# Tokens stage written out without its loop, with ranks, gate turn and gate broadcast rearranged

## The chip, the cores and the metric

One Trainium2 chip, one core. The metric is the device time of the whole program in microseconds (us), as the median of several runs. A trace of one execution is taken besides; its times and spans are quoted below.

## The reference

Input `x` is (4, 2048, 256). It is layer-normed; the sum of `x`, a helical attention over 16 heads and a mixture-of-experts layer is the output. What matters for the edited part is the mixture:

```python
shared = silu(X @ sW1 + sb1) @ sW2 + sb2
activation = sqrt(softplus(X @ routing_W.T + expert_bias))      # 8 experts
top_vals, top_idx = top_k(activation, 2)
combine = sum(one_hot(top_idx, 8) * top_vals[..., None], axis=-2)
hdn = silu(einsum('nd,edh->enh', Xf, rW1) + rb1[:, None, :])
y = einsum('enh,ehd->end', hdn, rW2) + rb2[:, None, :]
routed = einsum('ne,end->nd', combine, y)
```

All products are in float32; the kernel splits each operand of TensorE into a rounded high part and a low rest and adds three products.

## The kernel before

Three functions run one after the other: `tokens` (layer norm, the projections q, k, v, the router and the mixture), `attention`, and `project` (output projection and final sum). Each works through DRAM scratch tensors: `QS` and `KS` (q and k, high and low parts), `VS`, `PART` (x plus the mixture), `GS` (the gates of one tile, 8 rows of 512).

`tokens` works on 16 tiles of 512 tokens, four to a batch. The function `batch(b, first, last)` is written once for each engine. Batches 0 and 3 are straight code; batches 1 and 2 are one hardware loop on each engine (`Fori(1, B - 1)`, two turns). Engines are ordered by semaphores alone, and each engine and SyncE's DMA queue run strictly in the order of the code.

One tile `t` on each engine:

- **TensorE** (L349 is the helper `exact`, six products in a row): `project_qk(0)`, `project_qk(1)`, four sub-tiles of v and router logits in two PSUM banks (sub-tile 2 waits until VectorE has taken sub-tile 0), `project_qk(2)`, `project_qk(3)`; then the second layer of tile t-1 in four quarters `s` of 28 products each (L365 bias, L374, L375, L378 for the nine experts), with `turn_gate(t)` (L356, the gates turned by matmuls with the identity) behind the bias of the fourth quarter; then the first layer of tile t for experts e = 0 to 8 (0 is the shared one), with the transposes of the next tile's x after e = 4.
- **VectorE**: `take_vr` (L476, L478) out of PSUM; the router chain up to softplus (L553 to L568) with three `low_hid` of tile t-1 between; `low_qk(0)` and `low_qk(1)` (L468); then it waits for GpSimd's root `active` and ranks the experts with five instructions on 128x256 (L581 to L586), makes the gates (L589, three), `low_qk(2)`, `low_qk(3)`, the means of the next x (L447 to L452), `take_y` (L484), `split_gate` (L489, L491), `normalise` (L458), `take_y`, `low_hid(0)` (L502), `weigh_hid` 1 to 3 (L498, hidden layer times broadcast gate), `low_xt` (L464), and for e = 4 to 8 `weigh_hid(e)` and `low_hid(e - 3)`.
- **ScalarE**: rounding of q and k (L274), exp and ln of the router (L301, L303) with a table load on either side, `copy_gate_t` (L279), silu (L285) and rounding of the hidden layer (L292), rounding of the transposed x (L255). The hidden layer has a ring of 6 slots, so silu of e = 6 waits for `low_hid(0)`.
- **GpSimd**: the root `active` = softplus to the power 0.5 (L241) and the layer norm's `rstd` (L231, L233).
- **SyncE**, in this order: `load_x(t + 2)`; for m = 0 to 3 the high and the low part of q and k (L189), after m = 1 the store of v (L193); after `gate_t_out` the store of the gates to `GS` (L198, 16 KB); after that has landed the broadcast of `GS` to all partitions as `gate_b` in two transfers of four experts, 1 MB each (L201); then `store_y(t - 1)` (L148).

The order around the change as the code has it on SyncE:

```python
for part, (src, ready) in enumerate(((qk_hi, qk_hi_ready), (qk_lo, qk_lo_ready))):
    sp.wait_ge(ready, t * 4 + m + 1)
    sp.dma_start(rows[:, part]...)
```

so a later high part cannot pass an earlier low part.

Of the kernel before, what the change touches and what calls it, by code (L numbers as in the profile page):

```python
# [9 lines left out]
ALU = mybir.AluOpType  # L10
ACT = mybir.ActivationFunctionType
AX = mybir.AxisListType
# [4 lines left out]
NE, FH = 8, 128  # L17
# [32 lines left out]
def tokens(nc, a):  # L50

    with ExitStack() as ctx:
# [67 lines left out]
        qk_out = sem("qk_out")  # L120
        gate_out, gate_in = sem("gate_out"), [sem("gate_in0"), sem("gate_in1")]
        v_out, y_out = sem("v_out"), sem("y_out")
# [5 lines left out]
        ROUTER_STEPS = 9  # L128
        LATE_IN = 5 * 16
        LATE_LOWS = 3  # L130
        QK_OUT = 8 * 16
        T = B * TILES

        with nc.Block() as block:

            @block.sync
            def _(sp):
# [25 lines left out]
                for part, (lo, hi) in enumerate(W_PARTS):  # L163
                    sp.dma_start(w_raw[:, :, lo:hi], a["wcat"].rearrange("(c p) n -> p c n", p=P)[:, :, lo:hi]).then_inc(w_in[part], 16)
                    if part == 0:
                        sp.dma_start(a["bqk_sb"][:, :], a["bqk"]).then_inc(bias_in, 16)
                        sp.dma_start(a["bvr_sb"][:, :], a["bvr"].partition_broadcast(P)).then_inc(bias_in, 16)
                load_x(1, 1)
                sp.dma_start(a["b1_sb"][:, :], a["b1"]).then_inc(late_in, 16)
                sp.dma_start(w2_raw, a["w2"]).then_inc(late_in, 16)  # L170
                sp.dma_start(b2_raw, a["b2"]).then_inc(late_in, 16)
                sp.dma_start(a["low_gate"][:, :], a["low_b2"]).then_inc(late_in, 16)
                sp.dma_start(a["earlier_sb"][:, :], a["earlier"].partition_broadcast(P)).then_inc(late_in, 16)
                sp.dma_start(low_row[:, :], a["low_row"]).then_inc(hel_in, 16)

                def batch(b, first, last):
                    for j in range(TILES):
# [21 lines left out]
                        sp.wait_ge(gate_out, (t + 1) * 16)  # L199
                        for k in range(2):  # L200
                            sp.dma_start(gate_b[:, k * 4:(k + 1) * 4, :],  # L201
                                         a["GS"][k * 4:(k + 1) * 4, :].rearrange("(o e) t -> o e t", o=1).broadcast_to([P, 4, TOK])).then_inc(gate_in[k], 16)
                        if first:
# [4 lines left out]
                batch(0, True, False)  # L208
                with sp.Fori(1, B - 1) as b:
                    batch(b, False, False)  # L210
# [8 lines left out]
            def _(pool):  # L219
# [26 lines left out]
                batch(0, False)  # L246
                with pool.Fori(1, B - 1) as b:
                    batch(b, False)
# [3 lines left out]
            def _(act):  # L252
# [14 lines left out]
                round_w(1)  # L267
                act.wait_ge(bias_in, 32)

# [55 lines left out]
                batch(0, True, False)  # L325
                with act.Fori(1, B - 1) as b:
                    batch(b, False, False)
# [3 lines left out]
            def _(pe):  # L331
# [35 lines left out]

                def second_layer(t, s):

                    out = ps_y[:, s // 2, (s % 2) * E:(s % 2 + 1) * E]  # L370
                    for e in range(NX):
                        if s == 0:
                            pe.wait_ge(hid_hi_ready, t * NX + e + 1)
                        pe.matmul(out, hid_hi[:, e, s * P:(s + 1) * P], w2_hi[:, e, :], start=False, stop=False)  # L374
                        pe.matmul(out, hid_hi[:, e, s * P:(s + 1) * P], w2_lo[:, e, :], start=False, stop=False)  # L375
                        if s == 0:
                            pe.wait_ge(hid_lo_ready, t * NX + e + 1)
                        mm = pe.matmul(out, hid_lo[:, e, s * P:(s + 1) * P], w2_hi[:, e, :], start=False, stop=(e == NX - 1))  # L378
                    if s % 2:
                        mm.then_inc(y_mm, 1)  # L380

                def batch(b, first, last):
                    for j in range(TILES):
# [30 lines left out]
                        if not start:  # L414
                            for s in range(SUB):
                                bias(t - 1, s)
                                if s == SUB - 1:
                                    turn_gate(t)
                                second_layer(t - 1, s)
                        for e in range(NX):  # L420
# [13 lines left out]
                batch(0, True, False)  # L434
                with pe.Fori(1, B - 1) as b:
                    batch(b, False, False)
# [6 lines left out]
            def _(dve):  # L443
# [50 lines left out]
                def weigh_hid(t, j, e):  # L494
                    dve.wait_ge(silu_done, t * NX + e + 1)
                    dve.wait_ge(gate_in[(e - 1) // 4], (t + 1) * 16)
                    slot = hid[:, (j * NX + e) % RING, :]
                    dve.tensor_tensor(slot, slot, gate_b[:, e - 1, :], ALU.mult).then_inc(gated, 1)  # L498
# [35 lines left out]
                low_w(1)  # L534
                dve.wait_ge(bias_in, 32)

                def batch(b, first, last):
                    for j in range(TILES):
# [30 lines left out]
                        if not (first and j == 0):  # L569
                            low_hid(t - 1, j - 1, NX - 1)  # L570
                        low_qk(t, 0)
                        low_qk(t, 1)
                        if first and j == 0:
                            low_qk(t, 2)
                            low_qk(t, 3)
                            split_w2()

                        dve.wait_ge(active_ready, t + 1)
                        mine = active[:, :, :].rearrange("p s (e o) -> p s e o", o=1).broadcast_to([P, SUB, NE, NE])
                        other = active[:, :, :].rearrange("p s (o e) -> p s o e", o=1).broadcast_to([P, SUB, NE, NE])  # L580
                        dve.tensor_tensor(above[:, :, :, :], other, mine, ALU.is_gt)  # L581
                        step(dve.tensor_tensor(level[:, :, :, :], other, mine, ALU.is_equal))
                        earlier = a["earlier_sb"][:, :].rearrange("p (o e f) -> p o e f", o=1, e=NE).broadcast_to([P, SUB, NE, NE])
                        step(dve.tensor_tensor(level[:, :, :, :], level[:, :, :, :], earlier, ALU.mult))
                        step(dve.tensor_tensor(above[:, :, :, :], above[:, :, :, :], level[:, :, :, :], ALU.add))
                        dve.tensor_reduce(rank[:, :, :], above[:, :, :, :], AX.X, ALU.add).then_inc(rank_ready, 1)  # L586
                        dve.wait_ge(rank_ready, t + 1)
                        for r in range(3):
# [9 lines left out]
                        if not (first and j == 0):  # L598
                            take_y(t - 1, (j - 1) % 4, 0)
                            split_gate(t, j)  # L600
                        if first:
# [3 lines left out]
                        if more:  # L605
                            normalise(t + 1, j + 1, (j + 1) % 4)
                        if first and j == 0:
                            split_gate(t, j)
                        else:
                            take_y(t - 1, (j - 1) % 4, 1)  # L610
                        low_hid(t, j, 0)
                        for e in range(1, 4):
# [7 lines left out]
                batch(0, True, False)  # L620
                with dve.Fori(1, B - 1) as b:
                    batch(b, False, False)
# [720 lines left out]
```

## Time and profile before

| | us |
|---|---|
| median of 3 runs | 3896.62 (3896.19 to 3897.67) |
| the profiled execution | 3899.82 |
| its span, first to last instruction | 3897.7 |
| busy in the span: TensorE | 3712.9 (95%) |
| VectorE | 2829.0 (73%) |
| ScalarE | 2589.7 (66%) |
| GpSimd | 115.8 (3%) |

Times in the trace are us from the first instruction; L is the line of the program; a row's first number is its start, the second its length, and in square brackets stands how long the engine was idle before it and what ended that. SPq is SyncE's queue of DMA issues, whose length is that of the issue and not of the transfer. Shares of busy time are means over stages: the edited stage is about the first sixth of the span. Matmuls are pipelined, so the pitch between two starts is shorter than the length of one.

### The profile page before, as it was taken

The numbers are of one execution on the slowest core, as the hardware profiler recorded it, in microseconds if no ns is written. First come the engines' busy times: TensorE is split into PE (matmuls) and PEld (weight loads), VectorE is DVE, ScalarE is ACT, GpSimd is POOL, SyncE is SP. The second block draws the span as 40 slices with busy tenths as digits, with TensorE's granted clock in tenths as the row PEclk, the third lists the DMA queues.
The fourth block names the chain that finished last, engine by engine and source line by source line (L and its number), as shares of the span: only waits on it lengthen the run. The fifth ranks groups of instructions, "written<-read, shape, count | busy, mean of one in ns | idle before, by whom it ended". The sixth has DMA issues, their size and how long they took to land. (4 is left out here: it accounts for less than half of the span.)

```text
span 3897.7 us, 62227 instructions
## 1 busy us (share of the span) xinstructions
PE 3712.9 (95%) x21474; PEld 2648.0 (68%) x21474; DVE 2829.0 (73%) x3875; ACT 2589.7 (66%) x2796; POOL 115.8 (3%) x62
## 2 busy tenths in 40 slices
PE   7999995999999999999999999999999999999977
PEld 6888885666666666666666666666666666666655
DVE  6666666777777777777777777777777777777732
ACT  4454543777777777777777777777777777777750
POOL 1211210000000000000000000000000000000000
PEclk9999997999999999999999999999999999999998
DMA  7655454555555555555555555555555555555427
GB/s 217 197 151 153 153 156 119 106 109 109 109 109 110 109 108 109 109 108 109 109 109 107 108 109 108 108 108 108 108 108 108 108 108 109 107 111 109 97 51 252
DMA packets 291774, 467.32 MB, mean 120 GB/s; under 512 B 66701, under 2 KB 157355, under 8 KB 281323
## 3 DMA queue, kind: packets, MB, share of 16 engines
q1 hardware_dynamic: 283242, 457.85, 50.9%
q10 hardware_dynamic: 8448, 8.39, 0.6%
q8 instruction: 49, 0.80, 0.1%
q14 instruction: 35, 0.28, 0.0%
HBM read 180.63 MB, written 83.10 MB: 68 GB/s over the span
## 5 line engine op out<-in xcount | busy, mean ns | idle before, releaser
L827 ACT ACTIVATE sb_probs<-ps_attention 128x1024 f32<-128x1024 f32 x2048 | 1970.2, 1028 | 794.7 <-PE ps_attention L888 733.6
L888 PE MATMUL ps_attention<-sb_qa,sb_ka 128*128 128x512 f32 x4096 | 1302.0, 399 | 5.4 <-issue 5.4
L888 PE MATMUL ps_attention<-sb_qb,sb_kb 114*128 114x512 f32 x4096 | 1288.5, 395 | 0.0
L888 PEld LDWEIGHTS ps_attention<-sb_qa,sb_ka 128*128 128x128 f32 x4096 | 766.6, 190 | 278.4 <-issue 112.3
L900 PE MATMUL ps_attention<-sb_probs,sb_v_ones 128*32 128x512 f32 x8192 | 916.2, 593 | 0.0
L888 PEld LDWEIGHTS ps_attention<-sb_qb,sb_kb 114*128 114x128 f32 x4096 | 775.8, 189 | 180.5
L900 PEld LDWEIGHTS ps_attention<-sb_probs,sb_v_ones 128*32 128x32 f32 x8192 | 355.0, 110 | 454.4 <-issue 252.9
L1008 DVE COPY sb_q_own<-ps_attention 128x512 f32<-128x512 f32 x128 | 87.9, 687 | 183.2 <-PE ps_attention L920 183.2
L1115 DVE RECIPROCAL sb_o_sum<-sb_o_sum 128x512 f32<-128x512 f32 x64 | 214.6, 3353 | 2.2
L285 ACT ACTIVATE sb_hid<-ps_tokens,sb_b_sb 128x512 f32<-128x512 f32 x144 | 99.2, 689 | 130.4 <-PE ps_tokens L349 107.6
L349 PE MATMUL ps_tokens<-sb_xt_hi,sb_w_hi 128*128 128x512 f32 x416 | 168.1, 404 | 10.8 <-issue 5.7
L349 PE MATMUL ps_tokens<-sb_xt_hi,sb_w_lo 128*128 128x512 f32 x416 | 165.9, 399 | 0.0
L349 PE MATMUL ps_tokens<-sb_xt_lo,sb_w_hi 128*128 128x512 f32 x416 | 165.8, 399 | 0.0
L378 PE MATMUL ps_tokens<-sb_w_hi,sb_hid_lo 128*128 128x256 f32 x576 | 163.1, 283 | 1.7 <-DVE sb_hid_lo L502 1.7
L374 PE MATMUL ps_tokens<-sb_w_hi,sb_hid_hi 128*128 128x256 f32 x576 | 164.3, 285 | 0.0
L375 PE MATMUL ps_tokens<-sb_w_lo,sb_hid_hi 128*128 128x256 f32 x576 | 163.4, 284 | 0.0
L920 PE MATMUL ps_attention<-sb_k_src,sb_hel_w 112*128 112x512 f32 x256 | 108.2, 425 | 57.0 <-DVE sb_k_own L1008 57.0
L1068 DVE TENSOR_REDUCE sb_row_max<-ps_attention 128x4 f32<-128x512 f32 (+1 forms) x192 | 154.4, 860 | 0.0
L1080 DVE TENSOR_SCALAR sb_shift_hi<-ps_attention 16x128 fp32r<-16x128 f32 x64 | 17.8, 279 | 184.3 <-PE ps_attention L949 184.3
L1008 DVE COPY sb_q_mate<-ps_attention 128x512 f32<-128x512 f32 x128 | 88.5, 691 | 84.0 <-PE ps_attention L920 84.0
L1102 DVE COPY sb_o_sb<-ps_attention 128x512 f32<-128x512 f32 x64 | 44.3, 692 | 141.5 <-PE ps_attention L900 141.5
L498 DVE TENSOR_TENSOR sb_hid<-sb_hid,sb_gate_b 128x512 f32<-128x512 f32 x128 | 84.9, 684 | 84.3 <-DMA sb_gate_b<-GS 84.3
(140 smaller groups left out, 4258.4 us busy)
## 6 DMA issues: line engine op xcount, KB each, us to landing
sb_ka<-sb_k_high SPq DMA_DIRECT2D x256, 256.0 KB, 4.4
sb_gate_b<-GS SPq DMA_DIRECT2D x32, 1024.0 KB, 6.7
sb_qa<-sb_q_high SPq DMA_DIRECT2D x128, 256.0 KB, 3.8
sb_qb<-sb_q_high SPq DMA_DIRECT2D x128, 256.0 KB, 4.6
sb_qa<-sb_q_low SPq DMA_DIRECT2D x128, 256.0 KB, 5.3
sb_kb<-sb_k_low SPq DMA_DIRECT2D x128, 256.0 KB, 5.3
sb_q_src<-QS SPq DMA_DIRECT2D x128, 128.0 KB, 5.6
sb_k_src<-KS SPq DMA_DIRECT2D x128, 128.0 KB, 2.6
```

Source lines behind the costliest of these rows:

```text
L285: act.activation(hid[:, (j * NX + e) % RING, :], ps_a[:, e % 2, :], ACT.Silu, bias=a["b1_sb"][:, e:e + 1]).then_inc(silu_done, 1)
L349: mm = pe.matmul(out, lhs[l](c), rhs[r](c), start=(k == 0), stop=(k == len(terms) - 1))
L374: pe.matmul(out, hid_hi[:, e, s * P:(s + 1) * P], w2_hi[:, e, :], start=False, stop=False)
L375: pe.matmul(out, hid_hi[:, e, s * P:(s + 1) * P], w2_lo[:, e, :], start=False, stop=False)
L378: mm = pe.matmul(out, hid_lo[:, e, s * P:(s + 1) * P], w2_hi[:, e, :], start=False, stop=(e == NX - 1))
L827: act.activation(probs[:, tb % GROUP, half * HALF:(half + 1) * HALF], ps_s[:, BUF[k], :], ACT.Exp, scale=0.125).then_inc(exp_done, 1)
L888: mm = pe.matmul(ps_s[:, BUF[k], c * 512:(c + 1) * 512], rows[K][s][0:depth, tb * P:(tb + 1) * P], rows[Q][s][0:depth, at:at + 512], start ...
L900: mm = pe.matmul(ps_o[32 * c:32 * c + 32, :], v_ones[:, s, V_SLOT[tb], :], probs[:, tb % GROUP, c * 512:(c + 1) * 512], start=(tb == 0), s ...
L920: pe.matmul(ps_h if out is None else out, hel_w[:, mine, :], src[:, chunk * 512:(chunk + 1) * 512], start=True, stop=True).then_inc(hel_re ...
L1008: dve.tensor_copy(dst[:, :].rearrange("p (q i) -> p q i", q=2)[:, :, chunk * 256:(chunk + 1) * 256], bank.rearrange("p (i q) -> p q i", q= ...
L1068: dve.tensor_reduce(row_max[:, 0, :].rearrange("p (q r) -> p r q", q=2)[:, blk:blk + blks, :], bank.rearrange("p (r q t) -> p r q t", q=2, ...
L1115: dve.reciprocal(o_sum[:, :], o_sum[:, :]).then_inc(o_step, 1)
```

## The change

In `tokens` only. (1) On each of the five engines the loop over batches 1 and 2 becomes a Python loop, that is, straight code. (2) VectorE's five ranking instructions move ahead of `low_qk(0)` and compare softplus in place of its root, so they wait for softplus and no longer for GpSimd; the gates follow `low_qk(1)` and wait for the root. The table `earlier` is loaded in the third place behind the biases and `bias_in` waits for it. (3) `turn_gate(t)` moves from behind the bias of the fourth quarter of the second layer to ahead of expert 5 in the third (`TURN_AT = 5`). `split_gate` moves behind the second `take_y`. (4) The broadcast of the gates goes in four transfers of two experts, each with a semaphore of its own.

```diff
-        gate_out, gate_in = sem("gate_out"), [sem("gate_in0"), sem("gate_in1")]
+        gate_out, gate_in = sem("gate_out"), [sem(f"gate_in{k}") for k in range(4)]
...
-        LATE_IN = 5 * 16
+        LATE_IN = 4 * 16
+        BIAS_IN = 3 * 16
         LATE_LOWS = 3
+        TURN_AT = 5
...
                         sp.dma_start(a["bvr_sb"][:, :], a["bvr"].partition_broadcast(P)).then_inc(bias_in, 16)
+                        sp.dma_start(a["earlier_sb"][:, :], a["earlier"].partition_broadcast(P)).then_inc(bias_in, 16)
...
-                        for k in range(2):
-                            sp.dma_start(gate_b[:, k * 4:(k + 1) * 4, :],
-                                         a["GS"][k * 4:(k + 1) * 4, :].rearrange("(o e) t -> o e t", o=1).broadcast_to([P, 4, TOK])).then_inc(gate_in[k], 16)
+                        for k in range(4):
+                            sp.dma_start(gate_b[:, k * 2:(k + 1) * 2, :],
+                                         a["GS"][k * 2:(k + 1) * 2, :].rearrange("(o e) t -> o e t", o=1).broadcast_to([P, 2, TOK])).then_inc(gate_in[k], 16)
...
-                with sp.Fori(1, B - 1) as b:
+                for b in range(1, B - 1):
                     batch(b, False, False)
...
-                def second_layer(t, s):
+                def second_layer(t, s, turned=None):
...
                     for e in range(NX):
+                        if turned is not None and e == TURN_AT:
+                            turn_gate(turned)
...
                                 bias(t - 1, s)
-                                if s == SUB - 1:
-                                    turn_gate(t)
-                                second_layer(t - 1, s)
+                                second_layer(t - 1, s, t if s == SUB - 2 else None)
...
-                    dve.wait_ge(gate_in[(e - 1) // 4], (t + 1) * 16)
+                    dve.wait_ge(gate_in[(e - 1) // 2], (t + 1) * 16)
...
+                        dve.wait_ge(soft_ready, t + 1)
+                        mine = softplus[:, :, :].rearrange("p s (e o) -> p s e o", o=1).broadcast_to([P, SUB, NE, NE])
+                        other = softplus[:, :, :].rearrange("p s (o e) -> p s o e", o=1).broadcast_to([P, SUB, NE, NE])
+                        dve.tensor_tensor(above[:, :, :, :], other, mine, ALU.is_gt)
+                        step(dve.tensor_tensor(level[:, :, :, :], other, mine, ALU.is_equal))
+                        earlier = a["earlier_sb"][:, :].rearrange("p (o e f) -> p o e f", o=1, e=NE).broadcast_to([P, SUB, NE, NE])
+                        step(dve.tensor_tensor(level[:, :, :, :], level[:, :, :, :], earlier, ALU.mult))
+                        step(dve.tensor_tensor(above[:, :, :, :], above[:, :, :, :], level[:, :, :, :], ALU.add))
+                        dve.tensor_reduce(rank[:, :, :], above[:, :, :, :], AX.X, ALU.add).then_inc(rank_ready, 1)
                         low_qk(t, 0)
                         low_qk(t, 1)
...
-
+                        dve.wait_ge(rank_ready, t + 1)
                         dve.wait_ge(active_ready, t + 1)
-                        mine = active[:, :, :].rearrange("p s (e o) -> p s e o", o=1).broadcast_to([P, SUB, NE, NE])
...
                             take_y(t - 1, (j - 1) % 4, 0)
-                            split_gate(t, j)
...
-                        if first and j == 0:
-                            split_gate(t, j)
-                        else:
+                        if not (first and j == 0):
                             take_y(t - 1, (j - 1) % 4, 1)
+                        split_gate(t, j)
```

The instructions that follow `mine` above stand, before the change, behind the wait for `active_ready`; the loop's header changes alike on the other four engines.

## Rows read from the trace of the kernel before

**Rows 1.** GpSimd's timeline over the tokens stage.

```profile
25.33 5.43 POOL L241 TENSOR_TENSOR sb_active<-sb_softplus,sb_powers 128x32 f32<-128x32 f32 x1 [16.56 <-DVE sb_softplus L568]
...
37.24 2.05 POOL L233 TENSOR_TENSOR sb_rstd<-sb_mean_var,sb_powers 128x4 f32<-128x4 f32 x1
61.87 5.81 POOL L241 TENSOR_TENSOR sb_active<-sb_softplus,sb_powers 128x32 f32<-128x32 f32 x1 [22.57 <-DVE sb_softplus L568]
...
73.68 1.01 POOL L233 TENSOR_TENSOR sb_rstd<-sb_mean_var,sb_powers 128x4 f32<-128x4 f32 x1
...
286.90 5.81 POOL L241 TENSOR_TENSOR sb_active<-sb_softplus,sb_powers 128x32 f32<-128x32 f32 x1 [24.30 <-DVE sb_softplus L568]
...
330.55 5.81 POOL L241 TENSOR_TENSOR sb_active<-sb_softplus,sb_powers 128x32 f32<-128x32 f32 x1 [30.83 <-DVE sb_softplus L568]
...
405.21 5.81 POOL L241 TENSOR_TENSOR sb_active<-sb_softplus,sb_powers 128x32 f32<-128x32 f32 x1 [24.32 <-DVE sb_softplus L568]
...
591.87 5.81 POOL L241 TENSOR_TENSOR sb_active<-sb_softplus,sb_powers 128x32 f32<-128x32 f32 x1 [24.79 <-DVE sb_softplus L568]
```

**Rows 2.** TensorE's waits in the first 660 us: total, times, longest.

```profile
PE ps_tokens L349 <- DVE sb_logit L478: 14.2, 14, 1.6
...
PE ps_tokens L349 <- issue: 5.7, 1, 5.7
```

**Rows 3.** VectorE's timeline in one steady tile.

```profile
405.05 0.68 DVE L502 TENSOR_TENSOR sb_hid_lo<-sb_hid,sb_hid_hi 128x512 fp32r<-128x512 f32 x1
405.65 1.40 DVE L468 SCALAR_TENSOR_TENSOR sb_qk_lo<-ps_tokens,sb_bqk_sb,sb_qk_hi 128x512 fp32r<-128x512 f32 x2
411.06 0.43 DVE L581 TENSOR_TENSOR sb_above<-sb_active 128x256 f32<-128x256 f32 x1 [4.00 <-POOL sb_active L241]
...
413.22 0.40 DVE L589 SCALAR_TENSOR_TENSOR sb_gate<-sb_rank,sb_active 128x32 f32<-128x32 f32 x3
...
427.30 1.90 DVE L498 TENSOR_TENSOR sb_hid<-sb_hid,sb_gate_b 128x512 f32<-128x512 f32 x3 [4.99 <-DMA sb_gate_b<-GS]
...
436.26 0.42 DVE L476 TENSOR_TENSOR sb_v<-ps_tokens,sb_bvr_sb 128x256 f32<-128x256 f32 x1
```

**Rows 4.** SyncE's DMA issues in the same tile, from its timeline.

```profile
406.57 0.64 SPq L189 DMA_DIRECT2D QS<-sb_qk_lo  x1
...
410.40 4.26 SPq L189 DMA_DIRECT2D KS<-sb_qk_hi  x1
...
417.75 1.28 SPq L198 DMA_DIRECT2D GS<-sb_gate_t  x1
422.80 0.80 SPq L201 DMA_DIRECT2D sb_gate_b<-GS  x2
```

**Rows 5.** SyncE's waits in the first 640 us: total, times, longest.

```profile
SPq L189 <- DVE sb_qk_lo L468: 99.6, 31, 7.7
SPq L201 <- DMA GS<-sb_gate_t: 61.7, 16, 4.7
...
SPq L198 <- ACT sb_gate_t L279: 0.5, 1, 0.5
```

**Rows 6.** DMA engines' busy tenths, 40 slices of 403 to 435 us.

```profile
DMA  5100004455699964355555530279999989999700
```

**Rows 7.** TensorE's timeline where the loop turns back.

```profile
319.45 0.76 PE L349 MATMUL ps_tokens<-sb_xt_hi,sb_w_hi 128*128 128x512 f32 x1 [5.67 <-issue]
```

**Rows 8.** The long period: busy (count) PE, PEld, DVE, ACT, POOL; clock; DMA share, GB/s.

```profile
298.43:342.08 43.65, 37.98 (x233) 33.83 (x232) 25.60 (x64) 18.39 (x28) 7.02 (x3) 0.96 0.45 135
```

**Rows 9.** TensorE's timeline of the steady tile at the turn of the gates.

```profile
414.45 1.06 PE L356 MATMUL ps_tokens<-sb_ident,sb_gate 128*128 128x128 f32 x8
```

**Rows 10.** The broadcast's transfers (tile sb_gate_b), all 16 tiles.

```profile
DMA to landing us min/median/max: 4.2/7.9/9.4
```

**Rows 11.** VectorE's timeline beside tile 0's root for the layer norm.

```profile
37.14 1.28 DVE L525 SCALAR_TENSOR_TENSOR sb_hel<-sb_xn,sb_low_row,sb_hel 112x1024 fp32r<-112x1024 f32 x1
```

**Rows 12.** A small transfer on the page: KB each, us to landing.

```profile
sb_k_src<-KS SPq DMA_DIRECT2D x128, 128.0 KB, 2.6
```

More of the change, by code:

```diff
@@ L172, in _ @@
                 sp.dma_start(a["low_gate"][:, :], a["low_b2"]).then_inc(late_in, 16)
-                sp.dma_start(a["earlier_sb"][:, :], a["earlier"].partition_broadcast(P)).then_inc(late_in, 16)
                 sp.dma_start(low_row[:, :], a["low_row"]).then_inc(hel_in, 16)
@@ L246, in _ @@
                 batch(0, False)
-                with pool.Fori(1, B - 1) as b:
+                for b in range(1, B - 1):
                     batch(b, False)
@@ L267, in _ @@
                 round_w(1)
-                act.wait_ge(bias_in, 32)
+                act.wait_ge(bias_in, BIAS_IN)
                 def round_qk(t, m):
@@ L325, in _ @@
                 batch(0, True, False)
-                with act.Fori(1, B - 1) as b:
+                for b in range(1, B - 1):
                     batch(b, False, False)
@@ L434, in _ @@
                 batch(0, True, False)
-                with pe.Fori(1, B - 1) as b:
+                for b in range(1, B - 1):
                     batch(b, False, False)
@@ L534, in _ @@
                 low_w(1)
-                dve.wait_ge(bias_in, 32)
+                dve.wait_ge(bias_in, BIAS_IN)
                 def batch(b, first, last):
@@ L576, in batch @@
                             split_w2()
+                        dve.wait_ge(rank_ready, t + 1)
                         dve.wait_ge(active_ready, t + 1)
-                        mine = active[:, :, :].rearrange("p s (e o) -> p s e o", o=1).broadcast_to([P, SUB, NE, NE])
[L580 to L587, printed above, removed]
                         for r in range(3):
@@ L620, in _ @@
                 batch(0, True, False)
-                with dve.Fori(1, B - 1) as b:
+                for b in range(1, B - 1):
                     batch(b, False, False)
```

## The prediction

> **What bounds the kernel now.** I read, in this order: GpSimd's timeline, as a stopwatch of tiles; TensorE's waits; VectorE's and SyncE's timelines of one steady tile, the one whose power starts at 405.21; SyncE's waits; the DMA view of that tile. The diff edits `tokens` alone, whose sixteen tiles are done some 45 us after the last power of 591.87 [rows 1]; attention and `project` are the same code before and after.
>
> GpSimd's power (L241) starts once per tile, right after softplus, so its starts measure the period [rows 1]. From tile 1 (61.87) to tile 7 (286.90) there are six periods in 225.03, from tile 8 (330.55) to tile 15 (591.87) seven in 261.32: 13 periods, mean 37.41. The one between, 286.90 to 330.55, is 43.65. It is not where the loop is entered or left but where it turns back.
>
> TensorE is busy nearly all of a period (37.98 us even in the one of 43.65) [rows 8]. Its largest waits in this stage are for L478, the logits that VectorE takes out of PSUM: 14.2 us in 14 waits, so 1.0 us per tile; next to it one wait called "issue", 5.7 us [rows 2]. The first says that VectorE comes late to `take_vr`. In our tile it works without a pause from 427.30 to `take_vr` at 436.26, and before 427.30 it was idle for 4.99 us, for the broadcast of the gates [rows 3]. So the chain that sets the tile is: softplus, `low_qk(0)`, the stores of q, v and k, the store of the gates, the broadcast, `weigh_hid` and `low_hid`, `take_vr`, next softplus. TensorE by itself would take about 37.41 - 1.0 = 36.4, a little less as it restarts slowly; I take 36.3.
>
> What sets the broadcast? SyncE issues in a fixed order. The low half of q's first store starts at 406.57, just after the first `low_qk` (405.65, half of 1.40) [rows 3, 4]. Everything behind it follows in one string: the k store behind v's holds SyncE 4.26 us, the store of the gates goes out at 417.75, the broadcast, once they have landed, at 422.80 [rows 4]. Over the 16 tiles SyncE waited for `gate_t` once, 0.5 us; for `low_qk` 31 times, 99.6 us; for the gates' landing 61.7 us [rows 5]. The DMA view agrees: in its 40 slices of 0.8 us the engines are empty from 404.6 to 407.8, then at work without a gap until 422, then full with the broadcast [rows 6]. The gates' 16 KB queue behind a megabyte of k. So the turn of the gates is **not** on the path; the start of the q stores is.
>
> **The change, part by part.**
> (1) Loops written out. TensorE's 5.67 us gap ends at 319.45 with a matmul of 0.76 us [rows 7]; the granted clock of that period is 0.96 [rows 8]. The gap also covers that tile's wait for logits. All together: 43.65 - 37.41 = 6.24. Tiles 0 to 3 and 12 to 15 are straight code already and none has such a gap, so the new straight code should have none: **-6.24**. Bounds: -4.7 if only the gap goes (5.67 less the 1.0 that it covers), -7.3 if that tile then has no late logits.
>
> (2) Ranks ahead of `low_qk(0)`. Five VectorE instructions, 411.06 to 413.22, which is 2.16; less the wait in front of L589 and the overlap with which an instruction starts (405.65 lies 0.08 before the end of the one at 405.05) it is 2.05 [rows 3]. They fill half of an idle wait for GpSimd of 4.00. But `low_qk(0)` and (1) slide from 405.65 to 407.70, and queued behind them on SyncE are: QS low of m=0, QS high and low of m=1, VS, four KS stores, the gates' store, the broadcasts, `store_y` and `load_x`. If the string moves as a whole the gates land **2.05 later**. `low_qk(2)` and (3) come some 2 us earlier, but the k stores that need them are held by the queue anyway: 0. Bounds: 0 if slack downstream takes the delay up, 2.3 if the five lengthen beside GpSimd.
>
> (3) Turn inside the third quarter: thirteen matmuls earlier, at a pitch of about 0.12 some 1.6 us, so at 412.9 in place of 414.45 [rows 9]. The power ends at 411.02 and the three instructions of `gate` (0.40) about 411.45 [rows 1, 3]: 1.4 us in hand. The store of the gates waits for SyncE's string, not for the turn: **0**, and at most the 0.5 of the one wait [rows 5]. Were the string gone, it would be worth up to 1.5 a tile.
>
> (4) Four transfers. The first half landed at 427.30 or just before, 4.5 us after its issue at 422.80 [rows 3, 4]; landings range from 4.2 (first halves) to 9.4 us (second halves), so a half takes about 4 us and a quarter 2 [rows 10]. With quarters, e=1 and 2 are there about 2 us ahead of e=3, and VectorE does two `weigh_hid` meanwhile, at a pitch of 0.61 (three in 1.90) [rows 3]. It wants the third quarter about 3 us after the second and the fourth 5 us after: both in time. Its late run gets shorter by the two: **-1.2**. Bounds: -1.8 (e=3 there as soon as they are done and a third hidden), +0.5 if two quarters take longer than the half did.
>
> (5) `split_gate` behind `take_y`: they lie ahead of VectorE's 4.99 us idle wait for the broadcast, which covers any shift [rows 3], and `normalise` moves up unused: 0. The load of `earlier` ahead of the second part of the weights: at the start of the run; 0, at most 0.5.
>
> **The sum.** Per tile 2.05 - 1.2 = +0.85 on the chain, and since VectorE is late in every one of these tiles it counts in full. Periods of tiles 1 to 14, the lap's among them: 14 x 0.85 = +11.9. Tile 0: here the turn waits for `low_qk(2)`, which moves too: +0.85. The end: tile 15's second layer follows `low_hid` without cover, but waits also for the second half of the broadcast: +0.4. Lap: -6.24. **Total +6.9.** Against the profiled execution, 3899.82 (span 3897.7 and 2.1 around it): 3906.7. The median of the runs shown is 3.2 lower: 3896.62 + 6.9 = **3903.5**. About 0.2% (7.8 us) is what a measurement of this kernel can tell from no change.
>
> One rule of the Trainium skill speaks against four transfers: DMA: Bandwidth & Descriptors, section Anatomy of one DMA, gives a DMA about 2.0 us and its bytes over 436e3 (a fit for transfers that GpSimd issues). By it a half costs 4.4 us, which the trace agrees with (4.5), and a quarter 3.2; strictly in a row e=3 would land 1.9 later and the sum be +35. Another speaks against the ranks' new place: GPSIMD Engine Reference, Key points, has GpSimd share its SBUF interfaces with VectorE instructions that have two SBUF inputs. Rivals C and B work these out from rows.
>
> **The rivals.**
> A. *The delay of the q stores doesn't reach the gates.* For it: SyncE is blocked 4.26 us and DMA thins to 0.3 to 0.4 between 415.0 and 416.6 [rows 4, 6]; if that hole has a clock of its own, a later start is taken up in it. Against: the block begins at an issue of the same string and ends as v's store drains, so it should move too. Delay gone: VectorE is done 1.2 earlier and TensorE's 36.3 takes over: 14 x -1.1 - 6.24 = -21.6: **3875**. Half of it gone: 14 x (0.85 - 1.0) - 6.24, and little at the ends: -8.5: **3888**.
> B. *The ranks stretch the power (slower).* For it: `rstd`'s power took 2.05 us at 37.24 beside L525, whose two inputs lie in SBUF, and 1.01 at 73.68 [rows 1, 11]. Our tile's power takes 5.81, beside one such instruction (405.05) at its start, tile 0's 5.43 beside none [rows 1, 3]: 0.38 for 0.6 us of it, so 1.3 more for 2.05. That makes 7.1, and the turn needs the gates at 412.9, which a power of up to 5.81 + 1.4 = 7.2 meets. A longer one makes TensorE stand in the third quarter, first in place of its wait for logits (1.85 by then), so it decides from 9.1 on. Doubled (11.6) it gives +2.5 per tile: **3938**.
> C. *Each quarter pays a fixed time of its own (slower).* The nearest row for a small one has 128 KB landing in 2.6 us [rows 12]; if up to 2 us of that are fixed and paid one after the other, e=3 lands 1 to 2 later: +1 to +2 in 15 tiles, **3918 to 3933**. It decides once e=3 lands over 5.5 us after the first issue.
> D. *The written-out code has to be fetched*, with small gaps in the eight tiles that were a loop. Against: the eight straight ones show none. 3 to 6 us: 3908.
>
> **How the numbers follow.** Forecast (3899 to 3910, 0.3 us per tile either way) 0.60; A whole 0.12; A half 0.14; B and C together 0.11; D 0.03. The range 3884 to 3914 leaves out A whole and most of B and C. Faster by over 0.2% (under 3888.8): A whole and most of A half, 0.23. Slower (over 3904.4): B, C, D and not quite half of the forecast, 0.38. Within: 0.39.
>
> **What would show it.** GpSimd's starts: none 43 apart (step 1), all others 38.2 to 38.3. The second L189 store 3.4 us after the power's start in place of 1.4, the gates' store 14.6 in place of 12.5, still without a wait for `gate_t` (steps 2, 3). VectorE's idle time at L498 in two pieces, two `weigh_hid` between them (step 4). TensorE's waits for the logits near 1.9 per tile. I am wrong if the gates' store goes out no later than now (A), if the power is over 7.2 us (B), or if e=3 starts over 5.5 us after the first broadcast's issue (C).

## The result and the profile after

The changed kernel takes 3912.93 us (median of 5 runs, 3910.81 to 3915.02) against 3896.19 for the kernel before (5 runs): ratio 1.0047, 95% interval 1.0035 to 1.0058. It is **16.7 us slower** where 6.9 were forecast. The profiled execution takes 3910.81, its span is 3909.0.

GpSimd's timeline, against [rows 1]; the root is now L243:

```profile
26.30 6.30 POOL L243 TENSOR_TENSOR sb_active<-sb_softplus,sb_powers 128x32 f32<-128x32 f32 x1 [17.42 <-DVE sb_softplus L570]
...
64.33 5.81 POOL L243 TENSOR_TENSOR sb_active<-sb_softplus,sb_powers 128x32 f32<-128x32 f32 x1 [24.02 <-DVE sb_softplus L570]
...
336.55 5.82 POOL L243 TENSOR_TENSOR sb_active<-sb_softplus,sb_powers 128x32 f32<-128x32 f32 x1 [28.12 <-DVE sb_softplus L570]
...
375.92 5.81 POOL L243 TENSOR_TENSOR sb_active<-sb_softplus,sb_powers 128x32 f32<-128x32 f32 x1 [28.64 <-DVE sb_softplus L570]
...
414.36 5.81 POOL L243 TENSOR_TENSOR sb_active<-sb_softplus,sb_powers 128x32 f32<-128x32 f32 x1 [27.71 <-DVE sb_softplus L570]
...
610.29 5.81 POOL L243 TENSOR_TENSOR sb_active<-sb_softplus,sb_powers 128x32 f32<-128x32 f32 x1 [27.81 <-DVE sb_softplus L570]
```

The lap is gone: the fifteen periods lie between 38.0 and 40.9, none at 43. The fourteen of tiles 1 to 14 take 610.29 - 64.33 = 545.96, mean 39.00. Before, the fourteen with the lap took 530.00 [rows 1]. The power is 5.81 as it was (6.30 in tile 0, 5.43 before): from tile 1 on the ranks didn't stretch it. By the last tile's power the kernel is 18.4 us late (610.29 against 591.87). Behind it only the rest of the last tile has any of the change, and yet the two profiled executions differ there by 7.1 us the other way (3298.7 against 3305.8). Over all the kernels of this document that rest lies between 3295.2 and 3305.8, and the kernel before has the longest; no run shows why. So the effect of an edit is read below from the stage, and the total is given beside it.

TensorE's waits in the first 680 us (total, times, longest), against [rows 2]:

```profile
PE ps_tokens L351 <- DVE sb_logit L480: 23.1, 15, 1.8
...
PE ps_tokens L351 <- ACT sb_hid L287: 11.5, 10, 4.2
```

The waits for logits went from 14.2 to 23.1, and a new kind stands beside them, for silu. ScalarE's silu waited in turn 17 times, 30.3 us, for `low_hid`, which gives the slots of the ring back: the same lateness of VectorE, felt earlier in the tile. The "issue" wait is gone.

SyncE in the tile whose power starts at 375.92, and its waits (total, times, longest) over the stage, against [rows 4, 5]:

```profile
379.23 0.64 SPq L191 DMA_DIRECT2D QS<-sb_qk_lo  x1
...
382.90 4.41 SPq L191 DMA_DIRECT2D KS<-sb_qk_hi  x1
...
390.37 1.25 SPq L200 DMA_DIRECT2D GS<-sb_gate_t  x1
395.42 1.75 SPq L203 DMA_DIRECT2D sb_gate_b<-GS  x4
```

```profile
SPq L203 <- DMA GS<-sb_gate_t: 61.6, 16, 4.4
...
SPq L200 <- ACT sb_gate_t L281: 0.6, 1, 0.6
```

The low half of q goes out 3.31 after the power's start (1.36 before), the gates' store 14.45 after it (12.54), the broadcast 19.50 (17.59). The string moved as one piece, by 1.9 us. It still waited only once for `gate_t`, 0.6 us, although TensorE turned the gates at 383.60.

VectorE in the same tile, against [rows 3]:

```profile
375.76 0.68 DVE L504 TENSOR_TENSOR sb_hid_lo<-sb_hid,sb_hid_hi 128x512 fp32r<-128x512 f32 x1
376.36 0.48 DVE L576 TENSOR_TENSOR sb_above<-sb_softplus 128x256 f32<-128x256 f32 x1
...
378.12 0.42 DVE L581 TENSOR_REDUCE sb_rank<-sb_above 128x32 f32<-128x256 f32 x1
378.46 1.40 DVE L470 SCALAR_TENSOR_TENSOR sb_qk_lo<-ps_tokens,sb_bqk_sb,sb_qk_hi 128x512 fp32r<-128x512 f32 x2
381.84 0.40 DVE L591 SCALAR_TENSOR_TENSOR sb_gate<-sb_rank,sb_active 128x32 f32<-128x32 f32 x3 [1.98 <-POOL sb_active L243]
...
392.24 0.69 DVE L504 TENSOR_TENSOR sb_hid_lo<-sb_hid,sb_hid_hi 128x512 fp32r<-128x512 f32 x1 [0.71 <-ACT sb_hid_hi L294]
399.46 1.99 DVE L500 TENSOR_TENSOR sb_hid<-sb_hid,sb_gate_b 128x512 f32<-128x512 f32 x3 [6.53 <-ACT sb_hid L287]
...
408.52 0.42 DVE L478 TENSOR_TENSOR sb_v<-ps_tokens,sb_bvr_sb 128x256 f32<-128x256 f32 x1
```

L576 is the first of the five ranking instructions and L581 the last. The ranks begin at 376.36, `low_qk(0)` at 378.46: 2.10 us. The wait for the root is down to 1.98. The first `weigh_hid` starts at 399.46, 4.04 after the broadcast's first issue; the third at about 400.77 (399.46 + 1.99 less the 0.68 of one), **5.35 after it**. The forecast put the third at 4.5. The first half of the broadcast in the steady tile before, then the first and the second quarter in this tile, each from its own issue (the second is issued 0.4 after the first):

```profile
DMA to landing us min/median/max: 4.5/4.5/4.5
```

```profile
DMA to landing us min/median/max: 3.9/3.9/3.9
```

```profile
DMA to landing us min/median/max: 4.9/4.9/4.9
```

The idle wait ahead of 399.46 is 6.53 (4.99 before); L287 is named since both were awaited, but silu 1 had been done since 392.94, and the first quarter landed just before 399.46. The landings of the broadcast's transfers in all tiles, against [rows 10]:

```profile
DMA to landing us min/median/max: 3.9/6.1/9.8
```

### The profile page after: what moved, and what is told of

Same layout as the page of the kernel before. It is cut to its first block and busy times, and to the rows that moved or that the text cites. A ratio compares the mean times of both kernels' runs of the same rounds, so it can differ in the third digit from the quotient of the medians.

```text
span 3909.0 us, 61580 instructions
## 1 busy us (share of the span) xinstructions
PE 3716.5 (95%) x21474; PEld 2650.9 (68%) x21474; DVE 2832.4 (72%) x3875; ACT 2589.5 (66%) x2796; POOL 116.6 (3%) x62
## 5 line engine op out<-in xcount | busy, mean ns | idle before, releaser
L287 ACT ACTIVATE sb_hid<-ps_tokens,sb_b_sb 128x512 f32<-128x512 f32 x144 | 98.8, 686 | 160.5 <-PE ps_tokens L351 129.3
L351 PE MATMUL ps_tokens<-sb_xt_hi,sb_w_hi 128*128 128x512 f32 x416 | 169.7, 408 | 18.4 <-ACT sb_hid L287 11.5
```

The lines of the kernel that those rows point to most:

```text
L287: act.activation(hid[:, (j * NX + e) % RING, :], ps_a[:, e % 2, :], ACT.Silu, bias=a["b1_sb"][:, e:e + 1]).then_inc(silu_done, 1)
L351: mm = pe.matmul(out, lhs[l](c), rhs[r](c), start=(k == 0), stop=(k == len(terms) - 1))
```

## Experiments

All edits are to `tokens`. Ratios are of the kernel to the kernel before, with 95% intervals; "period" is the mean of tiles 1 to 14 from GpSimd's starts, and so are all means below unless said otherwise.

**loops_out**: the kernel before, only straight.

```diff
-                with pe.Fori(1, B - 1) as b:
+                for b in range(1, B - 1):
```

> The kernel before with only its loops written out. Theory: the turn-back of the loop cost 6.2 us once and nothing else hangs on it: 3890 us against 3896. Rival (straight code itself costs, by fetches or by the clock): 3896 or more. In the trace: all periods of GpSimd's root 36.9 to 38.1, none at 43.7.

3887.14, ratio 0.997 (0.996 to 0.9979). The periods are 36.9 to 38.1, and the last power starts 5.75 us earlier than before:

```profile
287.47 5.81 POOL L241 TENSOR_TENSOR sb_active<-sb_softplus,sb_powers 128x32 f32<-128x32 f32 x1 [24.24 <-DVE sb_softplus L568]
...
324.54 5.81 POOL L241 TENSOR_TENSOR sb_active<-sb_softplus,sb_powers 128x32 f32<-128x32 f32 x1 [24.24 <-DVE sb_softplus L568]
...
586.12 5.81 POOL L241 TENSOR_TENSOR sb_active<-sb_softplus,sb_powers 128x32 f32<-128x32 f32 x1 [24.54 <-DVE sb_softplus L568]
```

So the 6.2 us are about right in the stage. The medians differ by more, 10.3 us (3897.42 for the kernel before in this comparison), and the interval leaves no room for the 5.75 alone. In the two profiled executions the rest behind the last power is 5.2 us shorter (3300.6 against 3305.8), in code that is the same; why stays open. Straight code shows no price in the stage.

**ranks_behind**: the changed kernel with the two `low_qk` ahead of the ranks again.

```diff
+                        low_qk(t, 0)
+                        low_qk(t, 1)
                         dve.wait_ge(soft_ready, t + 1)
...
                         dve.tensor_reduce(rank[:, :, :], above[:, :, :, :], AX.X, ALU.add).then_inc(rank_ready, 1)
-                        low_qk(t, 0)
-                        low_qk(t, 1)
```

> The changed kernel with low_qk(0) and low_qk(1) again ahead of the five ranking instructions, all else as changed. Theory (the late q stores move the whole string of stores and the broadcast by 2 us): the first broadcast goes out 17.7 us after softplus in place of 19.6, periods fall from 38.95 to 36.9, and the run takes 3882 us. Rival (the order of the ranks is harmless and the rest of the change costs): 3910 to 3913.

3877.23, ratio 0.9949 (0.9931 to 0.9966): **36 us faster than the changed kernel by moving two instructions**, and faster than the kernel before.

```profile
61.54 5.81 POOL L243 TENSOR_TENSOR sb_active<-sb_softplus,sb_powers 128x32 f32<-128x32 f32 x1 [22.11 <-DVE sb_softplus L570]
...
577.65 5.81 POOL L243 TENSOR_TENSOR sb_active<-sb_softplus,sb_powers 128x32 f32<-128x32 f32 x1 [25.95 <-DVE sb_softplus L570]
```

```profile
PE ps_tokens L351 <- DVE sb_logit L480: 6.2, 13, 1.3
```

The fourteen periods take 516.11, mean 36.87, 2.13 less than changed. The delay of the q stores is the slowdown; the rival "order is harmless" falls.

**halves** and **behind_halves**: the changed kernel, and ranks_behind, with two transfers again.

```diff
-                        for k in range(4):
-                            sp.dma_start(gate_b[:, k * 2:(k + 1) * 2, :],
+                        for k in range(2):
+                            sp.dma_start(gate_b[:, k * 4:(k + 1) * 4, :],
...
-                    dve.wait_ge(gate_in[(e - 1) // 2], (t + 1) * 16)
+                    dve.wait_ge(gate_in[(e - 1) // 4], (t + 1) * 16)
```

> The changed kernel with the broadcast again in two transfers. Theory (a quarter lands late, so four transfers bring only 0.4 us per tile and not 1.2): 6 us more than the changed kernel, 3919. By the prediction's term of 1.2 per tile it would be 18 more, 3931. Rival (four transfers themselves make it slow): 3905 or less.

> The changed kernel with low_qk(0) and (1) ahead of the ranks and with two transfers, so what is left of the change is the straight code and the early turn with early ranks. Theory: both of these are off the path and this equals the loops written out alone, 3890 us; ranks_behind is then 5 us less, 3884. Rival (early gates bring something by themselves): 3880 or less.

halves: 3926.13, ratio 1.0072 (1.0048 to 1.0096), 13 more than changed, where 6 more were expected. behind_halves: 3884.90, ratio 0.9966 (0.9955 to 0.9977), 8 more than ranks_behind and equal to loops_out within its spread. So four transfers do help, by 0.3 us per tile in period without the delay (37.18 against 36.87) and 0.85 with it (39.85 against 39.00). Of the 0.85, 0.63 lies between the broadcast's issue and the third `weigh_hid`. Two tiles of halves (6 and 11), whose first half landed 7.5 and 6.2 after its issue, have a part in that; in the changed kernel the second quarter is late in the same two (6.5 and 6.4), and without them the periods still differ by 0.77 (39.54 against 38.77). Another 0.2 lies behind the third `weigh_hid`: from there to the next power tiles 1, 3 and 6 of halves take 0.8 to 1.8 us more than most, and in each of the three TensorE's granted clock is 0.50 for a while (100.4 to 103.8, 178.9 to 182.3, 291.6 to 298.4). That this is the reason is likely and not shown, as a like stretch in tile 11 (493.0 to 496.4) costs nothing there. Why the two tiles are late is open. Early ranks with an early turn, which is what behind_halves has over loops_out, bring nothing.

**turn_back**: the changed kernel with the turn behind the fourth quarter's bias.

```diff
-                                second_layer(t - 1, s, t if s == SUB - 2 else None)
+                                if s == SUB - 1:
+                                    turn_gate(t)
+                                second_layer(t - 1, s)
```

> The changed kernel with the turn of the gates again behind the bias of the fourth quarter. Theory: the store of the gates waits for SyncE's string and not for the turn, so nothing changes: 3913 within 2. Rival (the early turn helps or hurts): the gates' store leaves later and the run is up to 1.5 us per tile longer, 3936, or shorter if TensorE stood for it.

3914.78, ratio 1.0046 (1.0032 to 1.0061), so as changed (1.0047). The turn is off the path, as forecast.

**quarters_alone**: the kernel before with only the four transfers.

```diff
-                        for k in range(2):
-                            sp.dma_start(gate_b[:, k * 4:(k + 1) * 4, :],
+                        for k in range(4):
+                            sp.dma_start(gate_b[:, k * 2:(k + 1) * 2, :],
...
-                    dve.wait_ge(gate_in[(e - 1) // 4], (t + 1) * 16)
+                    dve.wait_ge(gate_in[(e - 1) // 2], (t + 1) * 16)
```

> The kernel before with only the broadcast in four transfers. Theory (e=3 waits for a second quarter that lands 0.9 later than the half did, which eats most of the two hidden instructions): -0.4 us per tile, 3890 us. By the prediction's term (-1.2 per tile, floor of TensorE at 36.3): 3881. Rival (four transfers cost by themselves): 3896 or more.

3886.02, ratio 0.9968 (0.9955 to 0.998). Its last power starts at 584.86 in place of 591.87: 7.0 us earlier, of which 1.45 is a shorter gap at the lap:

```profile
316.28 0.47 PE L349 MATMUL ps_tokens<-sb_xt_hi,sb_w_hi 128*128 128x512 f32 x1 [4.22 <-issue]
```

That leaves 0.4 us per tile, as the theory said, not 1.2 (0.5 by the thirteen periods without the lap, 36.90 against 37.41). The median fell by 11.5 us, more than the stage shows, again outside it.

**small_packets**: why does e=3 land late? behind_halves with each 1 MB transfer taking every second expert, so in runs of 2 KB. VectorE's second `weigh_hid` then waits for the second transfer.

```diff
-                            sp.dma_start(gate_b[:, k * 4:(k + 1) * 4, :],
-                                         a["GS"][k * 4:(k + 1) * 4, :]...
+                            sp.dma_start(gate_b[:, k::2, :],
+                                         a["GS"][k::2, :]...
...
-                    dve.wait_ge(gate_in[(e - 1) // 4], (t + 1) * 16)
+                    dve.wait_ge(gate_in[(e - 1) % 2], (t + 1) * 16)
```

> behind_halves with the same two transfers of 1 MB, but of every second expert each (0, 2, 4, 6 and 1, 3, 5, 7), so that a transfer goes in runs of 2 KB in place of 8 KB; VectorE's second weigh_hid then waits for the second transfer. Question: why do two quarters (4 KB runs) land 5.6 us after the first issue where one half (8 KB runs) lands after 4.7? Theory (the size of the runs): the first transfer lands 5.5 us or later after its issue. Rival (the number of transfers): 4.7 as before. The run is slower than behind_halves in either case, since e=2 comes late: by some 2.5 us a tile, 3920.

3960.06 in its one run. Landings over all tiles, of small_packets and then of behind_halves:

```profile
DMA to landing us min/median/max: 6.6/9.0/10.6
```

```profile
DMA to landing us min/median/max: 4.2/7.6/9.3
```

The same megabyte lands no sooner than 6.6 us after its issue in runs of 2 KB and from 4.2 on in runs of 8 KB; the means of tiles 1 to 14 are 6.94 and 4.71, with two quarters (4 KB) at 5.57 between. The number of transfers and the bytes are the same in the two; what differs is how they are cut and laid (the strided rows come from other places of `GS` too), so these 2.2 us are no time per transfer. That the step from 4.71 to 5.57 has the same cause is likely and not shown. The stage lost more than expected (4.7 us per tile and not 2.5): the second transfer, which the second `weigh_hid` awaits here, lands 9.87 after the first issue (8.58 in behind_halves).

**gates_first**, **first_halves**, **first_alone**, **first_straight**: SyncE's eight lines for the gates (L195 to L202) moved into the branch after v's store, ahead of the k stores. gates_first is ranks_behind with it, first_halves has two transfers besides, first_alone is the kernel before with this one edit, first_straight that without its loops.

```diff
                             if m == 1:
                                 sp.wait_ge(vr_out, (t + 1) * SUB)
                                 sp.dma_start(a["VS"]...).then_inc(v_out, 16)
+                                sp.wait_ge(gate_t_out, t + 1)
...
+                                sp.dma_start(a["GS"], gate_t[:, :]).then_inc(gate_out, 16)
+                                sp.wait_ge(gate_out, (t + 1) * 16)
+                                for k in range(4):
+                                    sp.dma_start(gate_b[:, k * 2:(k + 1) * 2, :],
...
-                        sp.wait_ge(gate_t_out, t + 1)
...
```

> The changed kernel with low_qk(0) and (1) ahead of the ranks, and on SyncE the gates' store and broadcast moved ahead of the four k stores. Theory (the broadcast is late only because the gates' 16 KB queue behind a megabyte of k): VectorE no longer waits for it, TensorE's own 36.3 per tile is left, 3874 us. Rival (the k stores behind the broadcast or the wait for the gates' landing then hold SyncE, and ScalarE's next round_qk(0) waits for them): periods of 37 or more, 3885 and up.

> gates_first with two transfers in place of four. Theory (with the broadcast ahead of the k stores VectorE has its gates long before it wants them): the split makes no difference, 3869 within 3, periods 36.3. Rival: the half's later landing is felt, periods over 36.5.

> The kernel before with one edit: the gates' store and broadcast ahead of the four k stores on SyncE. Loops, ranks, turn and two transfers as before. Theory (only the place in SyncE's order counts; the late turn gives the gates at 11.0 us after softplus, and the broadcast has landed by 17.5, when VectorE is ready for it): periods 36.3 to 36.5, the lap's 6.2 stays, 3875. Rival (early ranks and early turn are needed for it): 3885 or more.

> first_alone with its loops written out, and nothing else of the change. Theory (early ranks, early turn and four transfers bring nothing once the broadcast goes ahead of the k stores; what first_alone had over gates_first was the lap, 38.43 against 36.3): 3869 to 3870, periods 36.3 throughout. Rival (early gates have a part in it): 3872 or more.

| kernel | us | ratio (95%) |
|---|---|---|
| gates_first | 3868.86 | 0.9924 (0.9907 to 0.9941) |
| first_halves | 3868.41 | 0.9929 (0.9912 to 0.9945) |
| first_alone | 3872.00 | 0.9937 (0.992 to 0.9953) |
| first_straight | 3870.11 | 0.9923 (0.9906 to 0.9939) |

SyncE in a tile of gates_first (power at 351.58), VectorE in the same, and TensorE's waits for logits over the stage:

```profile
355.17 1.27 SPq L195 DMA_DIRECT2D VS<-sb_v  x1
360.95 0.30 SPq L200 DMA_DIRECT2D GS<-sb_gate_t  x1
362.42 1.75 SPq L203 DMA_DIRECT2D sb_gate_b<-GS  x4
364.21 0.63 SPq L191 DMA_DIRECT2D KS<-sb_qk_hi  x1
```

```profile
367.90 0.69 DVE L504 TENSOR_TENSOR sb_hid_lo<-sb_hid,sb_hid_hi 128x512 fp32r<-128x512 f32 x1 [0.72 <-ACT sb_hid_hi L294]
368.62 0.69 DVE L500 TENSOR_TENSOR sb_hid<-sb_hid,sb_gate_b 128x512 f32<-128x512 f32 x1
370.01 0.69 DVE L500 TENSOR_TENSOR sb_hid<-sb_hid,sb_gate_b 128x512 f32<-128x512 f32 x1 [0.69 <-ACT sb_hid L287]
```

```profile
PE ps_tokens L351 <- DVE sb_logit L480: 1.7, 1, 1.7
```

The gates' store takes 1.47 us until the broadcast follows (5.05 in the tiles shown of the kernels before and after; in the mean 1.79 against 5.20 and 5.13), the broadcast goes out 10.8 us after the power's start, and VectorE waits for silu, not for the gates. TensorE waits for logits once. The periods are 36.3 from tile 2 on (35.0 and 36.1 ahead of it), the floor of 36.3 that the prediction took. SyncE's waits in first_alone show where the turn gets on the path, since it now waits there in each tile:

```profile
SPq L198 <- ACT sb_gate_t L279: 94.1, 16, 6.1
...
SPq L201 <- DMA GS<-sb_gate_t: 17.9, 16, 1.2
```

and still nothing comes of it: with the late turn (first_alone, first_straight) the first `weigh_hid` starts 17.3 and 17.6 after the power, against 17.0 with the early one, and the periods of first_straight are 36.3 all the same. The four are equal within their intervals. One edit to the order of one queue gives 25 us, the change as made costs 17.

## Why the prediction was wrong

Until the last tile's power the forecast was +6.5 (14 x 0.85 + 0.85 - 6.24); measured are +18.4. By its steps:

- *What bounds the stage* (broadcast behind the k stores, behind `low_qk(0)`): right, and gates_first, which takes it away, lands on the floor. The chain can be followed in means of tiles 1 to 14, worked out from the timelines; its last part is nearly the same in all:

| | power to broadcast's issue | to third `weigh_hid` | to next power | period |
|---|---|---|---|---|
| loops_out | 17.56 | 6.02 | 13.74 | 37.31 |
| behind_halves | 17.49 | 6.01 | 13.68 | 37.18 |
| ranks_behind | 17.61 | 5.64 | 13.61 | 36.87 |
| the changed kernel | 19.63 | 5.67 | 13.70 | 39.00 |
| halves | 19.66 | 6.30 | 13.90 | 39.85 |

- *(1) The lap, -6.24*: right, -5.75 in the stage by loops_out.
- *(2) Ranks ahead of low_qk(0), +2.05 on the string*: right. The broadcast's issue moved by 1.91 (17.72 before, 19.63 now); undoing it gave 2.13 per tile. Rival A, in either size, didn't occur.
- *(3) The turn, 0*: right, by turn_back. The aside that it would be worth up to 1.5 a tile once the string is gone is not borne out: first_straight has the late turn and 36.32, gates_first the early one (and the other parts) and 36.31.
- *(4) Four transfers, -1.2 per tile*: **this term failed.** It took a quarter for 2 us of transfer, so that e=1 and 2 would be there some 2.5 us after the first issue and e=3 at 4.5. The order came as said: two `weigh_hid` go ahead of e=3. But the quarters land 4.25, 5.57, 7.65 and 9.04 after the first issue, where the halves landed at 4.72 and 8.56. The first quarter is only 0.5 ahead of the half, and the second 0.9 behind it. Either alone undoes most of the term. The third `weigh_hid` starts 0.09 after the second quarter's landing in each of the 16 tiles, so it does wait for it; yet with that quarter on time it could not have started before 4.34 + 2 x 0.61 = 5.56, as the first starts at 4.34. From the broadcast's issue to the third `weigh_hid` the mean is 5.67 now and 5.98 before: 0.31 gained, not 1.2.
- *The account*: 0.9 too little in 15 tiles is 13 us. The string's 1.91 in place of 2.05 takes 2 back, and tile 0's softplus, 1.0 later, is within what it wanders between the kernels here (24.7 to 26.3). That makes the 12 us missed at the last power; the medians end 10 us over the forecast, the rest being behind the stage.
- The bounds of term (4), -1.8 to +0.5, held the -0.31. Rival C's mark (e=3 over 5.5 us after the first issue) was just passed at 5.57, but its mechanism, a fixed time of each quarter paid one after the other, is not what the trace has: the second lands 1.3 after the first, which took 4.25. I priced a fixed time per transfer from a small one of 128 KB; small_packets delays the same bytes by 2.2 us with the number of transfers held. The quarters' 5.57 fits between as the step to 4 KB, but a quarter is also one more transfer, and how much each gives to their 0.9 was not tried apart: that cause stays open. [rows 10] could show neither, as it has only transfers of one run size.
- *(5) and B*: `split_gate`'s and `earlier`'s moves cost nothing that can be told (behind_halves has both and the period of loops_out). From tile 1 on the power is 5.81 as before, with `low_hid` and the ranks beside it, so B's 0.38 per 0.6 us of company doesn't hold there. In tile 0 the power did grow with the ranks beside it, from 5.43 to 6.30; B's rate would give 1.3 more. Why tile 0 alone grows is open.
- A slip of the reading: "its largest waits" leaves out 14.2 us in 2 waits for `normalise`, as long in total as those for the logits. They end by 40.84, ahead of the periods, and change nothing.
- The case that had 0.60 reached to 3910 and missed by 3, which term (4) more than accounts for; 3912.93 lies inside the range of 3884 to 3914.

By the Trainium skill, DMA: Bandwidth & Descriptors, section Anatomy of one DMA, two quarters strictly in a row would by its fit have put e=3 at an estimated 6.4. The trace (5.57) lies between that and the half's 4.7, and the sum by that rule (+35) was 18 too high where mine was 10 too low.

The sharing of SBUF interfaces that the Trainium skill names in GPSIMD Engine Reference, Key points, showed no cost from tile 1 on, for a power of 5.81 beside `low_hid` and four of the five ranks, which have two SBUF inputs each; tile 0's 6.30 against 5.43 would agree with one.

## What to carry to other kernels

Before filling an engine's idle wait with other work, look at what stands behind that wait on the engine: here four free microseconds on VectorE were in front of the instruction that releases a queue of nine stores, and their delay came through whole. A small transfer that gates the next step shouldn't queue behind a megabyte that nobody waits for; here one reordering of issues was worth 25 us, and the parts of the change that gained, together, 20 (ranks_behind). And when a transfer is split, don't take the first part to land in its share of the time: here half of the bytes landed only 0.5 us sooner, and the same bytes in two parts of shorter runs 0.9 later. Price it by a row with transfers and runs of that size.

## What the runs showed that was not expected

**Runs of a broadcast.** 1 MB out of the same 16 KB landed 4.71, 5.57 and 6.94 us after the first issue at runs of 8, 4 and 2 KB (behind_halves, the changed kernel and small_packets; at 4 KB it is two transfers of 512 KB, else one).

**The gap at a loop's lap differs between kernels.** TensorE's timeline at the lap of first_alone, and the DMA engines' tenths from 295 to 315 us there, and from 305 to 325 in the kernel before, 40 slices of 0.5 us each:

```profile
304.49 0.47 PE L349 MATMUL ps_tokens<-sb_xt_hi,sb_w_hi 128*128 128x512 f32 x1 [1.78 <-issue]
```

```profile
DMA  7245589999998755552100000015345200100000
```

```profile
DMA  0969899999998899999900000000010000000004
```

The gap is 1.78 us, beginning near 302.7 where the DMA engines are at 0.5 and then idle; in the kernel before it is 5.67 us [rows 7], beginning near 313.8 in the midst of the broadcast at 0.9. But the broadcast is over by 315.0, and 4.4 of the 5.67 us lie where the DMA engines are nearly idle. quarters_alone has 4.22, and its gap also begins in the broadcast. Packets of the kind "instruction" show near the lap in all three; that the gap is a wait for them is a guess, which no run here tells apart from other causes.

**Clock.** In the changed kernel two of TensorE's waits for logits, the longest (1.83 and 1.84 us), are followed by matmuls at half the clock. Busy time in stretches of the second wait and after it, and of the time after the first; behind the engines stand the granted clock, the DMA share and GB/s:

```profile
486.00:488.00 2.00, 0.16 (x2) 0.06 (x1) 2.00 (x6) 1.82 (x4) 0.00 (x0) 1.00 0.00 0
488.00:491.60 3.60, 3.60 (x15) 3.40 (x16) 1.56 (x8) 2.07 (x4) 0.00 (x0) 0.53 0.29 66
491.60:495.00 3.40, 3.40 (x20) 2.96 (x20) 3.23 (x11) 2.02 (x5) 0.70 (x1) 0.99 0.03 10
99.00:102.30 3.30, 3.30 (x11) 2.63 (x11) 2.82 (x11) 1.39 (x4) 0.00 (x0) 0.52 0.80 245
```

0.53 of full speed is the lower of the two levels, 1.2 GHz, nearly throughout; it was back at 2.4 GHz by 491.6. TensorE had stood for nearly all of the 2 us before (busy 0.16 of 2.00). After the first wait, which ended at 97.63, the clock fell only at 99.1 (last line, 0.52). The other long waits for logits, 1.6 to 1.75 us, were not followed by a fall; in turn_back three of 1.81 to 1.86 were not either. The fall at 488.2 is worth about 1 us: from that tile's third `weigh_hid` to the next power it is 14.66 where the other tiles have 13.6.
